# A modulated attention-and-feed-forward block: modulation columns by row sums of a transposed weight, a first block worked by input feature, and gate rows made on GpSimd

**Profiler page.** How to read it: one execution, slowest core, us unless ns; L and a number is a source line. 1 busy time by engine, 2 the same in 40 slices (tenths; PEclk the granted TensorE clock), 3 DMA queues, 4 the chain that set the end, 5 groups by cost and what they waited for, 6 DMA issues and landing times.

```text
span 946.0 us, 13880 instructions; the slowest of 8 cores (933.5 to 946.0 us)
## 1 busy us (share of the span) xinstructions
PE 813.6 (86%) x4408; PEld 397.6 (42%) x4408; DVE 528.0 (56%) x984; ACT 311.1 (33%) x722; POOL 48.2 (5%) x92
## 2 busy tenths in 40 slices
PE   0118877889888998999797999999999999999997
PEld 0113344435544454445443434444444444444443
DVE  1738468637774487356665703578325763267432
ACT  0104245534553466346721400334002331134200
POOL 1010000000000000210510300000000000000000
PEclk9999999899999999999999999999999999999999
DMA  8799472335453242592999941302131012200022
GB/s 207 206 246 245 129 252 91 111 113 164 144 174 134 89 145 80 116 226 82 153 176 218 204 97 65 114 1 90 47 86 46 0 46 67 84 28 1 23 67 67
DMA packets 46007, 109.61 MB, mean 116 GB/s; under 512 B 5360, under 2 KB 5616, under 8 KB 45936
## 3 DMA queue, kind: packets, MB, share of 16 engines
q1 hardware_dynamic: 32688, 85.47, 29.1%
q0 software_dynamic: 12672, 23.07, 15.4%
q10 hardware_dynamic: 576, 0.17, 0.1%
HBM read 114.99 MB, written 16.78 MB: 139 GB/s over the span
## 4 chain that ended last, share of the span: by engine, by line
PE 66%; DVE 12%; DMA 11%; issue 6%; ACT 4%; DVEq 1%; ACTq 0%; SPq 0%
PE pb L591 24%; PE pb L645 20%; PE pb L486 7%; PE pb L497 7%; DMA slot<-L_wmod 4%; PE pb L567 4%; ACT junk L721 2%; DVE gated L1004 2%; DMA xres<-L_attn_X 2%; DMA ones_sb<-ones 2%; DVE chain L987 1%; DMA slot<-L_attn_X 1%; DMA slot<-L_attn_Wv 1%; PE pb L543 1%; DVE acc L924 1%
## 5 line engine op out<-in xcount | busy, mean ns | idle before, releaser
L645 PE MATMUL pb<-hT,w1q 128*128 128x512 bf16 x1024 | 225.4, 381 | 9.3 <-DVE xres L1016 5.4
L591 PE MATMUL pb<-w2q,act 128*128 128x512 bf16 x1024 | 226.6, 381 | 3.4 <-DVE t L1143 3.4
L645 PEld LDWEIGHTS pb<-hT,w1q 128*128 128x128 bf16 x1024 | 100.0, 98 | 131.2 <-issue 14.3
L591 PEld LDWEIGHTS pb<-w2q,act 128*128 128x128 bf16 x1024 | 99.7, 98 | 121.0 <-issue 6.1
L830 ACT ACTIVATE u<-pb,be_c 128x512 bf16<-128x512 f32 x128 | 87.8, 687 | 161.4 <-PE pb L645 155.7
L1143 DVE SCALAR_TENSOR_TENSOR t<-u,ap_c,pb 128x512 f32<-128x512 bf16 x128 | 95.5, 746 | 40.7 <-ACT u L830 39.0
L1158 DVE TENSOR_TENSOR t<-pb,gb 128x512 f32<-128x512 f32 x32 | 22.1, 691 | 155.2 <-PE pb L591 155.2
L694 ACT ACTIVATE hT<-pb,sb_c,cb_c 128x512 bf16<-128x512 f32 x32 | 24.6, 774 | 145.4 <-PE pb L453 145.3
L1147 DVE TENSOR_SCALAR act<-t,vecs_sb 128x512 bf16<-128x512 f32 x128 | 62.5, 489 | 14.1 <-DVE t L1143 0.5
L486 PE MATMUL pb<-wg,hT 128*128 128x512 bf16 x256 | 61.0, 399 | 7.6 <-DVE cb_c L1084 4.0
L497 PE MATMUL pb<-hT,wq 128*128 128x512 bf16 x256 | 61.2, 382 | 6.2 <-DVE qring L959 3.1
(11 more groups left out here) (114 smaller groups left out, 772.3 us busy)
## 6 DMA issues: line engine op xcount, KB each, us to landing
slot<-L_wmod SPq DMA_DIRECT2D x48, 512.0 KB, 5.3
xres<-L_attn_X SPq DMA_DIRECT2D x32, 256.0 KB, 4.3
x_scratch<-xres SPq DMA_DIRECT2D x32, 256.0 KB, 2.9
slot<-x_scratch SPq DMA_DIRECT2D x16, 512.0 KB, 6.4
w1q<-L_ffn_W POOLq DMA_DIRECT2D x32, 256.0 KB, 14.7
w2q<-L_ffn_W POOLq DMA_DIRECT2D x32, 256.0 KB, 26.7
xres<-x_scratch SPq DMA_DIRECT2D x32, 256.0 KB, 3.4
OUT<-xres SPq DMA_DIRECT2D x32, 256.0 KB, 2.4
```

The costliest lines, as they stand in the source:

```text
L591: mm = tensor.matmul(p[:, :], act[:, fk, c * 128:(c + 1) * 128], w2[fk // 8][:, fk % 8, half * 512:(half + 1) * 512], start=(first and fk ...
L645: mm = tensor.matmul(p[:, :], w1[q][:, dk, f * 128:(f + 1) * 128], hT0[:, dk, :], start=(dk == 0), stop=(dk == 7))
```

**Timings so far.**

| | us |
|---|---|
| median of 3 runs | 946.09 (945.0 to 950.67) |
| span of the profiled core | 946.0 (8 cores: 933.5 to 946.0) |
| PE busy | 813.6 (86%) |
| VectorE busy | 528.0 (56%) |
| ScalarE busy | 311.1 (33%) |
| GpSimd busy | 48.2 (5%) |
| chain that ended last | PE 66%, VectorE 12%, DMA 11%, issue 6%, ScalarE 4% |

**Reference program.**

```python
mod = silu(c) @ wmod                      # (1024) @ (1024, 6*1024) -> sa, ca, ga, sb, cb, gb
ga, gb = (sign(g) * max(abs(g), 0.25) for g in (ga, gb))
h = layernorm(x) * (1 + ca) + sa
q, k, v = h @ Wq, h @ Wk, h @ Wv          # by head
ret = (q @ k.T / sqrt(128) * gamma_h ** (n - m), lower triangle) @ v
y = (ret - mean(ret)) / sqrt(var(ret) + 1e-6)         # by head, over 128
x = x + ga * ((silu(h @ W_G) * y) @ W_O)
h = layernorm(x) * (1 + cb) + sb
hid = h @ W1 + b1
x = x + gb * (relu(hid + p * sin(theta + 0.1 * hid)) @ W2 + b2)   # p: a constant by feature
```

**Change tried.**

- The host lays out the shift and scale parts of wmod transposed. A column of 128 values of a modulation vector is then one pass of VectorE: a 128x1024 tile times silu(c) as a row, summed along the row. Two passes (ca, sa) give what one block of 128 input features needs, and a small pass then modulates the transposed block, which ScalarE has copied without modulation.
- Early loads take eight slots. G and V of the first block are each summed over input features outermost, in eight banks at once, as soon as the features and weight rows of that step are there. The row means and the left half of Wv's centring stay on VectorE; the right half is GpSimd's.
- Wq and Wk are laid out by head, and loaded a head at a time after the first steps of Wv's centring. The factor of q (decay and 1/sqrt(128)) goes: it is folded into the epsilon of the head's normalisation. The mask is built on chip.
- GpSimd sums the two gate rows (a multiply and an add per item, through two slots, then one) and scales Wo by ga; PE makes the rows of ga inside the second block's G and V, ahead of bank 4, and VectorE clamps them at bank 8. The second modulation's columns are made in the third and fourth blocks' G and V.
- In the head steps VectorE does the states ahead of the gate, and no longer adds modulation rows or scales Wo.

```diff
-STREAM = ([("sa", k) for k in range(8)] + [("ca", k) for k in range(8)]
-          + [("wv", k) for k in range(8)] + [("x", 4 + c) for c in range(4)]
-          + [("ga", k) for k in range(8)] + [("wo", k) for k in range(8)]
-          + [("x", 8 + c) for c in range(4)]
-          + [("sb", k) for k in range(8)] + [("cb", k) for k in range(8)]
-          + [("x", 12 + c) for c in range(4)] + [("gb", k) for k in range(8)] + [("b2", 0)])
+STREAM = []
+for _dk in range(8):
+    STREAM += [("ca", _dk), ("sa", _dk)]
+STREAM += [("wv", k) for k in range(8)]
+N_EARLY = len(STREAM)
+STREAM += [("x", 4 + i) for i in range(12)]
...
+        b = i % 8 if i < first else (i - first) % 3 if i < wide else (i - wide + 3) % 8
...
+                sync.dma_start(silu_r[:, :], c_h.to_broadcast([128, D])).then_inc(s_crow, 16)
                 for c in range(4):
                     sync.dma_start(x0[c][:, :], X_h[c * 128:(c + 1) * 128, :]).then_inc(s_x0[c], 16)
-                for i in range(4):
-                    issue(i)
-                refill(("x", 7))
...
+                def head_weights(h):
+                    for dst, src in ((wq, Wq_h), (wk, Wk_h)):
+                        gpsimd.dma_start(dst[:, h, :, :], src[h * 128:(h + 1) * 128, :]
+                                         ).then_inc(s_wqk[h], 16)
...
+                def centre_right(k):
+                    x = slots[slot_of[ITEM[("wv", k)]]]
+                    gpsimd.wait_ge(s_vm, k + 1)
+                    gpsimd.tensor_tensor(wv[:, k, 512:1024].rearrange("p (h d) -> p h d", h=4),
+                                         x[:, 512:1024].rearrange("p (h d) -> p h d", h=4),
+                                         vmean[:, k % 2, 4:8].unsqueeze(2).to_broadcast([128, 4, 128]),
+                                         ALU.subtract).then_inc(s_wvp, 1)
+
+                def gate_load(i):
+
+                    slot = i % 2 if i < 16 else 0
+                    if i < 8:
+                        src = wmg_h[i * 128:(i + 1) * 128, :]
+                    elif i < 16:
+                        src = Wo_h[(i - 8) * 128:(i - 7) * 128, :]
+                    else:
+                        src = wmg_h[1024 + (i - 16) * 128:1024 + (i - 15) * 128, :]
+                    gpsimd.dma_start(gslots[slot][:, :], src).then_inc(s_lg[slot], 16)
...
+                def gate_add(i, k):
+                    x = gate_loaded(i)
+                    if k == 0:
+                        after(gpsimd.tensor_scalar(acc[:, :], x[:, :], silu_c[:, 0:1], None, ALU.mult))
+                    else:
+                        after(gpsimd.tensor_scalar(x[:, :], x[:, :], silu_c[:, k:k + 1], None, ALU.mult))
+                        after(gpsimd.tensor_tensor(acc[:, :], x[:, :], acc[:, :], ALU.add))
+                    gpsimd.sem_inc(s_gsum, 1)
...
-                attn_weight(wg, Wg_h, s_w["wg"])
-                gpsimd.wait_ge(s_cons, ITEM[("sa", 7)] + 1)
-                attn_weight(wq, Wq_h, s_w["wq"])
-                gpsimd.wait_ge(s_cons, ITEM[("ca", 7)] + 1)
-                attn_weight(wk, Wk_h, s_w["wk"])
+                gpsimd.wait_ge(s_x0[3], 16)
+                for dk in range(8):
+                    gpsimd.dma_start(wg[:, dk, :], Wg_h[dk * 128:(dk + 1) * 128, :]).then_inc(s_wg[dk], 16)
+                gpsimd.wait_ge(s_keep, 16)
+                gpsimd.wait_ge(s_cols, 16)
+                for h in range(8):
+                    op = gpsimd.tensor_scalar(maskg[:, h, :], keep[:, :], cols[:, h:h + 1], None, ALU.mult)
+                op.then_inc(s_maskg, 1)
+                for k in range(8):
+                    centre_right(k)
+                    if k >= 4:
+                        head_weights(k - 4)
+                for h in range(4, 8):
+                    head_weights(h)
+                gpsimd.wait_ge(s_silu, 2)
+                gate_load(0)
+                gate_load(1)
+                for i in range(8):
+                    gate_add(i, i)
+                    gate_load(i + 2)
+                for k in range(8):
+                    x = gate_loaded(8 + k)
+                    if k == 0:
+                        gpsimd.wait_ge(s_rowc, 2)
+                    after(gpsimd.tensor_tensor(wo[:, k, :], x[:, :], ga[:, :], ALU.mult))
+                    gpsimd.sem_inc(s_wos, 1)
+                    if k < 6:
+                        gate_load(10 + k)
+                for i in range(8):
+                    gate_load(16 + i)
+                    gate_add(16 + i, i)
                 wait_full(gpsimd, ("vg", 3, 7))
...
+                def first_vg(w):
+
+                    js = range(8) if w == "g" else range(8, 16)
+                    p = {}
                     for dk in range(8):
...
+                        if w == "g":
+                            tensor.wait_ge(s_h0, dk + 1)
+                            tensor.wait_ge(s_wg[dk], 16)
+                        else:
+                            tensor.wait_ge(s_cons, ITEM[("wv", dk)] + 1)
+                            tensor.wait_ge(s_wvp, dk + 1)
+                        wt = wg if w == "g" else wv
+                        for j in js:
+                            _, half, c = vg_kind(0, j)
+                            if dk == 0:
+                                p[j] = take(("vg", 0, j))
+                            mm = tensor.matmul(p[j][:, :], hT0[:, dk, c * 128:(c + 1) * 128],
+                                               wt[:, dk, half * 512:(half + 1) * 512],
+                                               start=(dk == 0), stop=(dk == 7))
+                            if dk == 7:
+                                mm.then_inc(sem_full(("vg", 0, j)), 1)
...
+                def gate_rows(i):
+
+                    t = 1 if i == 0 else 3
+                    tensor.wait_ge(s_gsum, 8 * i + 8)
+                    tensor.wait_ge(s_mask, 8 * t)
+                    tensor.wait_ge(s_ktm, 8 * t)
                     for half in range(2):
...
+                            tensor.wait_ge(s_wos, 8)
...
+                tensor.wait_ge(s_id, 16)
+                first_transposes()
+                first_vg("g")
+                first_vg("v")
                 for t in range(NT):
-                    for j in range(16):
-                        if t > 0:
-                            tail(t - 1, j)
-                        if t == 2 and j == 8:
-                            mod_cols_ring("cb")
+                    for j in range(16 if t > 0 else 0):
+                        tail(t - 1, j)
+                        if t == 1 and j == 4:
+                            tensor.wait_ge(s_ones, 16)
+                            gate_rows(0)
                         if t == 3 and j == 4:
-                            mod_rows("gb")
+                            gate_rows(1)
...
-                def mod_add(name, k):
...
+                def mod_column(name, k, dst):
+
                     x = loaded((name, k))
-                    if k == 0:
-                        vector.tensor_scalar(dst[:, :], x[:, :], silu_c[:, 0:1], None, ALU.mult
-                                             ).then_inc(s_cons, 1)
-                    else:
-                        vector.wait_ge(s_cons, ITEM[(name, k)])
-                        vector.scalar_tensor_tensor(dst[:, :], x[:, :], silu_c[:, k:k + 1], dst[:, :],
-                                                    ALU.mult, ALU.add).then_inc(s_cons, 1)
-
-                def clamp_rows(name, dst, scratch):
+                    vector.scalar_tensor_tensor(x[:, :], x[:, :], 1.0, silu_r[:, :], ALU.mult, ALU.mult,
+                                                accum_out=dst[:, k:k + 1]).then_inc(s_cons, 1)
+                    vector.wait_ge(s_cons, ITEM[(name, k)] + 1)
+
+                def first_modulate(dk):
+                    mod_column("ca", dk, ca_c)
+                    after(vector.tensor_scalar(ca_c[:, dk:dk + 1], ca_c[:, dk:dk + 1], 1.0, None, ALU.add))
+                    mod_column("sa", dk, sa_c)
+                    wait_copied(vector, ("hT", 0, dk))
+                    vector.tensor_scalar(hT0[:, dk, :], hT0[:, dk, :], ca_c[:, dk:dk + 1], sa_c[:, dk:dk + 1],
+                                         ALU.mult, ALU.add).then_inc(s_h0, 1)
...
                 def wv_centre(k):
                     x = loaded(("wv", k))
                     x3 = x[:, :].rearrange("p (h d) -> p h d", h=8)
                     mean = vmean[:, k % 2, :]
-                    vector.wait_ge(s_cons, ITEM[("wv", k)] - 1)
+                    if k >= 2:
+                        vector.wait_ge(s_cons, ITEM[("wv", k - 2)] + 1)
+                        vector.wait_ge(s_wvp, k - 1)
                     after(vector.tensor_reduce(mean, x3, AX.X, ALU.add))
-                    after(vector.tensor_scalar(mean, mean, 1.0 / 128.0, None, ALU.mult))
-                    vector.tensor_sub(wv[:, k, :].rearrange("p (h d) -> p h d", h=8), x3,
-                                      mean.unsqueeze(2).to_broadcast([128, 8, 128])
```

(215 more changed lines are left out.)

234 lines of the change are left out of this document (101 added, 133 removed).

**Predicted.** The prediction took the kernel to be bound by its loads, with full DMA engines, up to the end of the first V product. It summed 946 - 25 - 5 = 916 us, 80% range 893 to 934.

**After the run.** The edit cost 2.1% of the run time.

The changed kernel took 968.78 us in the median against 945.84 us for the kernel before. The ratio is 1.0209, with a 95% interval of 1.0176 to 1.0242: about 20 us slower. One of its four runs was disturbed (1075.9 us) and is left out of the ratio. In the profiled execution all eight cores agree: spans of 947.6 to 967.6 us, against 933.5 to 946.0.

A forecast was written before the change was run, and what follows sets the result against it.

The forecast's parts named there:

- The early part: Up to the second block: V ends near 83 us, some 29 us saved; second block begins near 133, 40 us earlier.
- The step that put the first output projection at 188 us and kept 25 us: First output projection, waiting for GpSimd's ga and Wo passes: near 188 us in place of 213.5, 25 us kept.
- Fourteen passes fewer: Head steps of the second block, with eight passes fewer in the third: about 5 us more saved.
- The rival named: GpSimd's passes, competing for SBUF, take 4 to 5 us more an item; projection beyond 230, end 965; slower: chance 0.04.

**Why the prediction was wrong.**

The forecast was 916 us (893 to 934); the kernel took 968.8 us, and it became slower where faster was forecast.

The main cause is two waits of PE, the matmul engine. The first is for ga, one of the modulation vectors, and for the weight Wo scaled by it, both made on GpSimd: 9.7 us ahead of ga's rows and 26.9 us ahead of the first output projection. With these passes back on VectorE alone, the kernel took 948.35 us, 20 us less. The second, up to 26.7 us, is ahead of the fourth block's head steps, where VectorE's queue stands behind the last columns of cb, another modulation vector, and behind tiles of the residual stream, all requested late. With cb's columns moved to the third block's head steps alone, the kernel took 941.21 us, 27 us less. With both edits it took 923.19 us, 2.75% faster than the kernel before and 7 us above the forecast.

- The early part was nearly right. V was forecast to end near 83 us and the second block to begin near 133; on the profiled core they came at 77 and 132.7. Taking Wq and Wk from ahead of Wv and running G and V by input feature, with fewer passes in the first steps, brought 41 us between the profiled cores, where 40 were priced. Part of that is luck: the profiled core of the kernel before was its latest to the second block. Between the medians of the eight cores the block began at 168.5 us before and 131.9 after, 37 us earlier.
- The step that put the first output projection at 188 us and kept 25 us was mis-sized. It priced GpSimd's part, 29 us of passes doubled for the loads, at 58 us, begun near 85. These terms do not give 188: they end near 143, ahead of the 173 at which PE itself would arrive (133 and the 40 us that it took from there before). GpSimd's part ended at 207. Of its 127 us, 20.5 were the first load, issued right behind the heads' weights; 50 the sum of ga, some 6.6 us an item, of which 5.2 are passes; 22 the way from the sum by PE and the clamp on VectorE to the first scaling, which had no price of its own; and 34 the eight scalings of 2.34 us, with loads of 4 to 10 us through two slots. On the profiled core 6 us of the lead were left. Between the medians of the eight cores nothing was: 204.0 us before, 206.7 after. With the passes on VectorE the projection began at 187.9, which is the forecast's 188 by luck.
- The step "Fourteen passes fewer", priced at 5 us with the eight of the third block, was mis-sized the other way. With cb's columns moved, the stretch from the first output projection to the first matmul of the feed-forward took 228.9 us between medians of the cores, against 246.3 before: 17 us less. Two waits of PE for the modulation rows' results, 4.0 and 2.1 us, are gone. Doing the states ahead of the gate is likely another part: after the first output projection PE waited 12.4 us for the states' cast in the kernel before, and 3.8 in this one. No run separates them.
- What failed most was a term that was not in the sum. The second modulation's passes were counted where they were taken away, in the head steps, and not where they were put, in the fourth block's G and V. Its last five tiles are asked for only at 370 us, when VectorE frees the slot that holds the bias b2, which waited for gb (the sync queue waited 16.3 us for it), and the four tiles of the feed-forward's first block only from 393 us on, behind them. That cost the 26.7 us, over half of it because the cast loads of W1 slow the late tiles: with the first quarter of W1 alone asked for later, the wait was at most 12.9 us and the kernel took 953.0. A smaller wait of the same kind, 8.7 us, is at the third block, where sb's columns stand ahead of the copy of q.
- The rival named, GpSimd's items slower by 4 to 5 us and an end at 965, gave nearly the right time by the wrong way. The projection was to slip beyond 230 and came at 207; the rest was the fourth block.
- From the first matmul with W1 to the first with W2 the changed kernel takes 96.2 us between medians, against 91.5, and every variant took 94.8 to 100.1. The trace shows the same pattern once more. PE waits 13.8 us for VectorE's last tile (3.4 before), and VectorE's queue stands there behind the normalisations of the feed-forward's second block, which waited 9.7 and 4.05 us for their tiles (2.4 and 0.7 before). Why these tiles came later is left open; no run isolates it.
- Added up between medians of the cores, the changed kernel is later by 2.7 us at the first output projection, by 8.6 us more at the first matmul with W1, by 4.7 more at the first with W2 and by 0.5 more at the end.

**What to carry to other kernels.**

Price moved work at its new place, not only at the old one: which in-order queue it joins, what stands behind it, and when its loads can be asked for. Here a small tile that waited for gb held the slot that five large ones needed. A lead at the start is worth only what the slowest chain to the next meeting point leaves of it; so follow every producer of that point, here ga and Wo, with its slots and load round trips, and not PE's path alone. And where a load is late, look whether it is asked for late or served slowly: here an earlier request saved 27 us, less traffic beside a late request 16 us, and the two together no more than the first.

**What was not expected of the hardware.**

- GpSimd's one-input pass is dearer than its two-input pass. Multiplying 128x1024 float32 by a column took 2.84 us (2835 to 2854 ns in 14 instances), adding two such tiles 2.34 to 2.69 us, 2.35 in the median. VectorE took 0.74 us for the same multiplication and 1.22 us for a two-input pass.
- The Trainium skill, GPSIMD Engine Reference, section 3.1 (Elementwise), gives 1.96 times VectorE's time for a two-input add; the trace agrees, with 2340 ns against 1218 ns for the scaling of Wo, 1.92 times. Its section 4.1 (Engine selection) calls one-input operations roughly line rate; here this pass took 3.9 times VectorE's (2844 against 736 ns in the median), and the measurement decides.
- GpSimd's two-input passes are slow by themselves and not by VectorE's traffic: a scaling took 2.34 us at 194 us, in 10 us in which VectorE was idle, and all eight took 2.33 to 2.35 us. The slowest two-input pass of a gate sum, 2.69 us, was 14% above the median.
- After a hole PE comes back at the lower of its two clock levels: the granted clock was 0.50 to 0.51 in the windows from 190 to 210 us, and the first eight matmuls of the output projection took 3.24 us, against 1.73 us for the next eight of the same size.
